# A Fourier-layer kernel: the column transform turned round, its table held still and the data streamed, and the finishing steps put in pairs

## The chip, the cores and the metric

One Trainium2 chip. The program runs on its 8 NeuronCores at once, each core on its own sixteen of the 128 images, without any exchange between cores. A core has a matrix engine (TensorE, in profiles PE, with its weight loads as PEld), VectorE (DVE), ScalarE (ACT), GpSimd (POOL), SyncE (SP, which here only issues DMAs), an SBUF of 128 partitions, and a PSUM of 8 banks, each with 512 fp32 words for every partition. TensorE alone writes matmul results, and only to PSUM. The metric is device time in microseconds (us), that of the slowest core.

## The reference

All data are fp32. Four spectral layers come first; an attention part and a mixture of experts on the 64 numbers per image row follow and are untouched.

```
x = coords @ fc0_w + fc0_b                    # 128 images, 64x64 points, 32 channels
for sw, cw, cb in four layers:
    x_ft = rfft2(x, norm='ortho')             # only 20x20 modes are used
    out  = einsum('bixy,ioxy->boxy', x_ft[:, :, :20, :20], sw)
    x1   = irfft2(out placed in zeros, norm='ortho')
    x2   = einsum('bchw,oc->bohw', x, cw) + cb
    x    = gelu(x1 + x2)
x = gelu(x @ fc1_w + fc1_b);  h = x @ fc2_w + fc2_b
...                                           # attention, layer norm, experts, layer norm
```

## The kernel before, in words

Everything is written out by hand: each engine has its own program, and `wait_ge` on semaphores orders them. One layer `l` passes through these stages on TensorE, in this order. An fp32 matmul of the program is carried out as two MATMULs, each with a weight load of its own; the counts in the profile are of those.

1. **Row transform** (L845). 32 steps of 8 matmuls, data as weights (64 columns), the table moving. ScalarE copies each step from PSUM to `Y` (L1023, semaphore `y_sb`).
2. **Column transform** (L850 to L873). Twelve steps `n`, four for each of three groups `tt` of eight row modes (the last group is half full). The data in `Y` are again the weights, in tiles of 128 rows by 64 columns, two tiles at a time (one in the last group), and the table `over_h` of 80 columns for real and imaginary input moves. VectorE copies each step from a ring of four PSUM banks to `F2` (L1116, `f2_sb`), and after each fourth step transposes that group in 32x32 blocks from SBUF to SBUF into `Xt` (L1122, `xt_sb`). In the first layer four `x0` matmul groups (L809), which ScalarE evacuates (L1011), stand between the steps.
3. **Mixing** (L897). 15 steps, a ring of four banks, `Xt` as weights of 32 columns, the spectral weights `W` moving; VectorE copies the results out (L1131, `s_sb`).
4. DMAs carry the mixed modes to `V` (L303).
5. **Inverse over rows**, `back_over_h(n)` (L913), 16 steps of two matmuls into a PSUM pair of banks (`Z_PAIRS`); VectorE transposes each pair into `ZS` (L1141, `z_dve`).
6. **Channel mixing**, `channels(m)` (L924), and **inverse over columns**, `finish(n)` (L938), which adds 32 small matmuls of 64 columns to the same banks (`OUT_PAIRS`); ScalarE applies the gelu and writes `x` (L1046, `x_ready`). `finish(n)` waits for its Z data (`z_dve`) and for `channels` (`c_ps`). `channels` waits until its banks have been read (`x_ready`).

The order of 5 and 6 is: `channels(0)`, `back_over_h` 0 to 7, and then for each `n` one `finish(n)`, one `back_over_h(8 + n)` as long as there is one, and after every odd `n` a `channels`. The results use three pairs of banks in turn, Z two, and after step 8 only one. GpSimd meanwhile spreads weights and folds `x` for the next layer.

## Time and profile before

| what | us |
|---|---|
| median of 3 runs | 600.35 (597.35 to 603.05) |
| the profiled execution | 598.21 |
| its span on the slowest core, core 7 | 596.2 |
| spans of the other cores | 586.4 to 592.8 |
| TensorE busy on core 7 | 510.7 |
| VectorE, ScalarE, GpSimd busy | 287.7, 223.4, 201.5 |

The profile is of one execution. A span runs from a core's first to its last instruction; 2.0 us of the execution's time lie outside it. A row of the timeline gives start and length in us, engine, line, operation, what it writes and reads, partitions (rows\*columns for TensorE) x elements, how many instructions were merged, and in brackets the idle time before them and who ended it ("issue": the engine waited for nothing that the profile shows). A row of a group gives the shape, the count, the busy time in us, the mean of one in ns, and the idle time before.

### The profile page before, as it was taken

Reading aid. Unit: us, or ns where it says so; the run is one execution under the profiler, and the core shown is the slowest. Engines: PE = TensorE matmul, PEld = TensorE weight load, DVE = VectorE, ACT = ScalarE, POOL = GpSimd, SP = SyncE. Lnnn points to the kernel's source line nnn. Section 1 sums busy time; section 2 is a strip of 40 time slices with the busy share of each in tenths; the row PEclk is TensorE's granted clock in tenths of the full one; section 3 lists DMA queues with packets and bytes.
Section 4 is the critical chain, followed back from the end, with each engine's and each line's share of the span. In section 5 each row is a group of like instructions: output and inputs, shape, how many; then the busy total and the mean of one; then the engine's idle time right before and its main releaser. Section 6 shows DMA issues by size and latency. Waiting matters only on the chain.

```text
span 596.2 us, 21386 instructions; the slowest of 8 cores (586.4 to 596.2 us)
## 1 busy us (share of the span) xinstructions
PE 510.7 (86%) x9965; PEld 337.8 (57%) x9965; DVE 287.7 (48%) x417; ACT 223.4 (37%) x326; POOL 201.5 (34%) x117
## 2 busy tenths in 40 slices
PE   7399997978899698889979988997997899986993
PEld 2388872535689454569935556993554422243562
DVE  0364377425466563645754464585540000277567
ACT  2034532324571013358001436700233577652442
POOL 1600420636935144874506397450000000233011
PEclk9599998679999879999975999996799899987997
DMA  5110014100001221000131100003300000000000
GB/s 118 27 51 2 3 25 143 55 5 3 9 3 25 71 87 47 3 9 3 25 97 60 47 3 8 4 24 110 134 4 3 2 1 0 1 0 0 1 1 18
DMA packets 8656, 18.42 MB, mean 31 GB/s; under 512 B 2232, under 2 KB 4408, under 8 KB 8440
## 3 DMA queue, kind: packets, MB, share of 16 engines
q1 hardware_dynamic: 6800, 16.10, 9.0%
q8 instruction: 78, 1.28, 0.9%
q10 hardware_dynamic: 1704, 0.96, 0.8%
q14 instruction: 10, 0.08, 0.0%
q0 software_dynamic: 64, 0.00, 0.0%
HBM read 10.24 MB, written 0.26 MB: 18 GB/s over the span
## 4 chain that ended last, share of the span: by engine, by line
PE 65%; DVE 20%; issue 7%; DMA 5%; ACT 3%; SPq 0%; ACTq 0%; DVEq 0%
PE ps L938 10%; PE ps L924 10%; PE ps L913 9%; PE ps L845 9%; PE ps L871 9%; PE ps L983 5%; DMA modes<-fc_b 3%; PE ps L969 3%; DVE modes L1131 3%; DVE modes L1141 2%; DVE arena L1073 2%; ACT arena L1046 2%; DMA arena<-modes 2%; DVE arena L1088 2%; DVE arena L1141 2%
## 5 line engine op out<-in xcount | busy, mean ns | idle before, releaser
L1046 ACT ACTIVATE arena<-ps,arena 128x1024 f32<-128x1024 f32 x64 | 70.3, 1114 | 188.8 <-PE ps L938 188.8
L280 POOL TENSOR_TENSOR arena<-arena 128x1024 f32<-128x1024 f32 (+1 forms) x52 | 83.3, 1634 | 165.0 <-DMA arena<-sw 89.0
L265 POOL TENSOR_TENSOR modes<-arena 128x1024 f32<-128x1024 f32 x42 | 98.3, 2377 | 52.4 <-ACT arena L1046 40.6
L1023 ACT ACTIVATE modes<-ps 128x320 f32<-128x320 f32 x128 | 61.1, 483 | 38.5 <-PE ps L845 30.9
L845 PE MATMUL ps<-arena 128*64 128x80 f32 x2048 | 72.9, 233 | 2.6 <-DVE arena L1088 2.0
L845 PEld LDWEIGHTS ps<-arena 128*64 128x64 f32 x2048 | 71.6, 138 | 4.1 <-DVE arena L1088 2.5
L1141 DVE STREAM_TRANSPOSE arena<-ps 128x1024 f32<-128x1024 f32 x32 | 40.0, 1250 | 69.0 <-PE ps L913 69.0
L924 PE MATMUL ps<-arena 64*64 64x512 f32 x512 | 67.0, 632 | 7.1 <-ACT arena L1046 4.7
L1088 DVE STREAM_TRANSPOSE arena<-modes 128x1024 f32<-128x1024 f32 x48 | 56.1, 1217 | 15.7 <-PE ps L938 8.0
L913 PE MATMUL ps<-arena 40*128 40x320 f32 x160 | 49.5, 741 | 13.8 <-DMA arena<-modes 9.2
L938 PEld LDWEIGHTS ps<-arena,modes 64*64 64x64 f32 x2048 | 40.6, 154 | 32.3 <-issue 21.1
L871 PEld LDWEIGHTS ps<-arena,modes 128*64 128x64 f32 x1280 | 53.6, 137 | 3.0 <-DVE arena L1116 2.3
L871 PE MATMUL ps<-arena,modes 128*64 128x80 f32 x1280 | 54.7, 233 | 0.0
L938 PE MATMUL ps<-arena,modes 64*64 64x64 f32 x2048 | 45.6, 244 | 8.1 <-issue 5.9
L1141 DVE STREAM_TRANSPOSE modes<-ps 128x1024 f32<-128x1024 f32 x32 | 38.8, 1238 | 26.1 <-PE ps L913 25.9
L938 PEld LDWEIGHTS ps<-arena 64*64 64x64 f32 x2048 | 33.9, 135 | 27.7 <-issue 23.4
L938 PE MATMUL ps<-arena 64*64 64x64 f32 x2048 | 36.4, 222 | 13.3 <-issue 10.2
L1116 DVE COPY arena<-ps 128x320 f32<-128x320 f32 (+1 forms) x48 | 22.7, 482 | 46.0 <-PE ps L871 46.0
L512 POOL TENSOR_TENSOR parts<-arena 128x512 fp32r<-128x512 f32 x2 | 2.5, 1263 | 116.7 <-DVE modes L1148 116.7
L913 PEld LDWEIGHTS ps<-arena 40*128 40x128 f32 x160 | 19.7, 284 | 37.9 <-issue 24.5
L924 PEld LDWEIGHTS ps<-arena 64*64 64x64 f32 x512 | 17.6, 138 | 37.6 <-issue 26.3
L1053 ACT ACTIVATE arena<-ps,arena 128x1024 f32<-128x1024 f32 x32 | 34.0, 1112 | 12.2 <-PE ps L983 12.1
(138 smaller groups left out, 516.9 us busy)
## 6 DMA issues: line engine op xcount, KB each, us to landing
arena<-sw SPq DMA_DIRECT2D x8, 640.0 KB, 5.3
arena<-modes SPq DMA_DIRECT2D x24, 100.0 KB
modes<-modes SPq DMA_DIRECT2D x24, 100.0 KB
arena<-tail_w SPq DMA_DIRECT2D x1, 1804.5 KB, 8.8
arena<-sw SPq DMA_DIRECT2D x4, 320.0 KB, 4.0
modes<-x SPq DMA_DIRECT2D x4, 256.0 KB
arena<-modes SPq DMA_DIRECT2D x16, 50.0 KB
arena<-modes ACTq DMA_DIRECT2D x8, 100.0 KB
```

Source lines behind the costliest of these rows:

```text
L265: ops.tensor_tensor(halves[e % 6].rearrange("p (h w) -> p h w", w=32), src[:, 0], src[:, 1], ALU.subtract if odd else ALU.add).then_inc(do ...
L280: nc.gpsimd.tensor_tensor(dst, src.to_broadcast([128, 8, Q, CH]), own.to_broadcast([128, 8, Q, CH]), ALU.mult).then_inc(w_spread, 1)
L845: m = mm(o[p:p + 64, :, odd], T[u % 2][:, c0 + p // 64:c0 + 128:2], over_w[:, 80 * odd:80 * odd + 80], start=True, stop=True)
L871: m = mm(bank(F2_RING[n % 4])[p:p + 64, 2 * KR * c:2 * KR * c + 2 * KR], Y[:, c0:c0 + 64], over_h[:, 2 * KR * ri:2 * KR * ri + 2 * KR], st ...
L913: m = mm(o, back_h[rows, :], V[g][rows, VW // 2 * oh:VW // 2 * oh + VW // 2], start=True, stop=True)
L924: ins = mm(bank8(OUT_PAIRS[(2 * m + i) % 3] + g)[cols], cw[rows, rows], xcols(2 * m + g, i)[rows], start=True, stop=False)
L938: m = mm(bank(OUT_PAIRS[n % 3] + g)[cols, 64 * h:64 * h + 64], ZS[o][q, z0:z0 + 127:2], back_w[q, q], start=False, stop=h == 7)
L1023: nc.scalar.activation(dst[:, :, :, 2 * u:2 * u + 2], src, ACT.Identity).then_inc(y_sb, 1)
L1046: nc.scalar.activation(dst, src, ACT.Gelu, bias=cb).then_inc(x_ready, 2)
L1053: nc.scalar.activation(gel[v % 4], pair, ACT.Gelu, bias=fc1_b).then_inc(g_sb, 1)
L1088: nc.vector.transpose(dst, src).then_inc(t_sb, 1)
L1141: nc.vector.transpose(dst, src).then_inc(z_dve, 1)
```

## The change

The column transform is turned round. The table `over_h` now has 20 columns for each of its parts and is the weight, in tiles of 64 rows by 32 columns (20 of them used); the data in `Y`, 256 columns at a time, move. `Y` is laid out anew for it (mode, channel, image), so that ScalarE writes runs of four words and not of two. There are six units `n` for twelve steps, each in a pair of PSUM banks, two pairs in turn; the two halves of the rows go to the two banks. VectorE transposes each unit straight from PSUM into one of six `Xt` buffers in two instructions (one for each of real and imaginary output); the twelve copies through `F2` are gone. The mixing reads its weights from there with a step of two words.

The finishing steps come in rounds of two: after six `back_over_h` comes `finish(0)`, then `back_over_h` 6 and 7 and `finish(1)`, and then rounds of two `back_over_h` (in the first four rounds), one `channels` and two `finish`. Z keeps two pairs throughout. The results have two pairs in the first five rounds and four pairs after.

```diff
-        Y_RING, F2_RING, S_RING, Z_PAIRS = (6, 7, 4, 5), (0, 1, 2, 3), (4, 5, 6, 7), (6, 4)
-        OUT_PAIRS = (0, 2, 4)
+        Y_RING, F2_PAIRS, S_RING, Z_PAIRS = (4, 5, 6, 7), (0, 2), (4, 5, 6, 7), (4, 6)
+        OUT_PAIRS = (0, 2) * 5 + (4, 6, 0, 2, 4, 6)
...
-                        if l and n == 2:
-                            pe.wait_ge(x_ready, l * 32 + 22)
+                        if l and n in (0, 2):
+                            pe.wait_ge(x_ready, l * 32 + 22 + n)
...
-                for n in range(12):
-                    tt, k = divmod(n, 4)
-                    M = 128 if tt < 2 else 64
-                    if tt == 0:
-                        pe.wait_ge(y_sb, l * 32 + 24 + 2 * (k + 1))
-                    if l == 0 and n in (2, 4, 6, 8):
...
-                        x0(n // 2 - 1)
...
-                    if n >= 4:
-                        pe.wait_ge(f2_sb, l * 12 + n - 3)
-                    for c in range(4):
+                for n in range(6):
+                    tt, k2 = divmod(n, 2)
+                    if n == 0:
+                        pe.wait_ge(y_sb, l * 32 + 32)
...
+                    if l == 0 and n in (1, 2, 3, 4):
+                        if n > 1:
+                            pe.wait_ge(x_ready, 4 * (n - 1))
+                        x0(n - 1)
+                    if n >= 2:
+                        pe.wait_ge(xt_sb, l * 6 + n - 1)
+                    for out_ri in range(2):
                         for ri in range(2):
-                            for p in range(0, M, 64):
...
+                            for q in range(4 if tt < 2 else 2):
+                                for e in range(2):
+                                    rows, t0, c0 = slice(64 * e, 64 * e + 64), MODES * (2 * ri + out_ri), (MODES * ri + 8 * tt + 2 * q + k2) * 256
+                                    m = mm(bank(F2_PAIRS[n % 2] + e)[32 * q:32 * q + MODES, 256 * out_ri:256 * out_ri + 256],
+                                           over_h[rows, t0:t0 + MODES], Y[rows, c0:c0 + 256], start=ri == 0, stop=ri == 1)
                     m.then_inc(f2_ps, 1)
...
-                for n in range(8):
+                for n in range(6):
                     back_over_h(n)
-                for n in range(16):
-                    finish(n)
-                    if n < 8:
-                        back_over_h(8 + n)
-                    if n % 2 and n < 15:
-                        channels(n // 2 + 1)
+                finish(0)
+                back_over_h(6)
+                back_over_h(7)
+                finish(1)
+                for n in range(1, 8):
+                    if n < 5:
+                        back_over_h(6 + 2 * n)
+                        back_over_h(7 + 2 * n)
+                    channels(n)
+                    finish(2 * n)
+                    finish(2 * n + 1)
...
+                for n in range(6):
+                    M = 128 if n < 4 else 64
+                    dve.wait_ge(f2_ps, l * 6 + n + 1)
+                    b = F2_PAIRS[n % 2]
+                    src = ps[0:M, b:b + 2, :].rearrange("p e (r c i) -> p r i c e", r=2, c=CH // 2)
+                    dst = Xt[n][0:M].rearrange("p (h r i e) -> p r i h e", r=2, i=G, e=2)
+                    for ri in range(2):
+                        m = nc.vector.transpose(dst[:, ri], src[:, ri])
+                    m.then_inc(xt_sb, 1)
```

`channels(m)` waits in rounds 1 to 4 for both gelus of the round before (`x_ready` 24 + 4m of its layer); before, for the first of them only.

What stands in a row, first on TensorE where the row transform ends and the column transform begins in the second layer (an output `64x80` is one of the old matmuls, `20x256` one of the new). Before:

```order
L845 MATMUL ps<-arena 64x2x40 x7
L871 MATMUL ps<-arena,modes 64x80 [waits x_ready,y_sb]
L871 MATMUL ps<-arena,modes 64x80 x15
L871 MATMUL ps<-arena,modes 64x80 [waits y_sb]
...
L871 MATMUL ps<-arena,modes 64x80 [waits f2_sb]
...
L871 MATMUL ps<-arena,modes 64x80 x7
L897 MATMUL ps<-arena 32x4x32 [waits w_spread,xt_sb]
```

Now, on the same engine and place:

```order
L844 MATMUL ps<-arena 64x2x40 x7
L869 MATMUL ps<-modes,arena 20x256 [waits x_ready,y_sb]
L869 MATMUL ps<-modes,arena 20x256 x63
L869 MATMUL ps<-modes,arena 20x256 [waits xt_sb]
L869 MATMUL ps<-modes,arena 20x256 x31
...
L869 MATMUL ps<-modes,arena 20x256 x15
L895 MATMUL ps<-arena 32x4x32 [waits w_spread,xt_sb]
```

The number of matmuls is the same, 160; the four waits for parts of `Y` became one for all of it, and the waits for a copy became waits for a transpose.

On VectorE, the same place, before (L1116 copies, L1122 transposes, L1131 empties the mixing's banks):

```order
L1116 COPY arena<-ps 128x40x8 [waits f2_ps] x4
L1122 STREAM_TRANSPOSE arena<-arena 128x40x16 [waits f2_sb]
L1122 STREAM_TRANSPOSE arena<-arena 128x40x16
...
L1116 COPY arena<-ps 64x40x8 [waits f2_ps] x3
L1122 STREAM_TRANSPOSE arena<-arena 64x40x16 [waits f2_sb]
L1122 STREAM_TRANSPOSE arena<-arena 64x40x16
L1131 COPY modes<-ps 128x32x8 [waits mix_ps,xt_sb]
```

Now:

```order
L1119 STREAM_TRANSPOSE arena<-ps 128x16x16x2 [waits f2_ps]
L1119 STREAM_TRANSPOSE arena<-ps 128x16x16x2
...
L1119 STREAM_TRANSPOSE arena<-ps 64x16x16x2 [waits f2_ps]
L1119 STREAM_TRANSPOSE arena<-ps 64x16x16x2
L1127 COPY modes<-ps 128x32x8 [waits mix_ps] x10
```

Twelve copies and six transposes became twelve transposes that read PSUM.

On TensorE in the finishing part of the second layer, one full round before (L938 is `finish`, L913 `back_over_h`, L924 `channels`):

```order
L938 MATMUL ps<-arena,modes 64x64 [waits c_ps,z_dve]
L938 MATMUL ps<-arena,modes 64x64 x31
L913 MATMUL ps<-modes,arena 128x16x20 [waits z_dve,v_loaded5]
L913 MATMUL ps<-modes,arena 128x16x20
L938 MATMUL ps<-arena,modes 64x64 [waits c_ps,z_dve]
L938 MATMUL ps<-arena,modes 64x64 x31
L913 MATMUL ps<-modes,arena 128x16x20 [waits z_dve,v_loaded5]
L913 MATMUL ps<-modes,arena 128x16x20
L924 MATMUL ps<-arena 64x512 [waits x_ready]
L924 MATMUL ps<-arena 64x512 x7
```

and now (L911 is `back_over_h`):

```order
L911 MATMUL ps<-modes,arena 128x16x20 [waits z_dve,v_loaded5]
L911 MATMUL ps<-modes,arena 128x16x20
L911 MATMUL ps<-modes,arena 128x16x20 [waits z_dve,v_loaded5]
L911 MATMUL ps<-modes,arena 128x16x20
L924 MATMUL ps<-arena 64x512 [waits x_ready]
L924 MATMUL ps<-arena 64x512 x7
L938 MATMUL ps<-arena,modes 64x64 [waits c_ps,z_dve]
L938 MATMUL ps<-arena,modes 64x64 x31
L938 MATMUL ps<-arena,modes 64x64 [waits c_ps,z_dve]
L938 MATMUL ps<-arena,modes 64x64 x31
```

The two `finish` of a round now stand next to each other, and so do the two `back_over_h`.

## Rows read from the trace of the kernel before

**Rows 1.** The page, parts 1 and 4: busy time by engine, and the chain.
```profile
PE 510.7 (86%) x9965; PEld 337.8 (57%) x9965; DVE 287.7 (48%) x417; ACT 223.4 (37%) x326; POOL 201.5 (34%) x117
...
PE 65%; DVE 20%; issue 7%; DMA 5%; ACT 3%; SPq 0%; ACTq 0%; DVEq 0%
```

**Rows 2.** Timeline of TensorE, third layer, column transform and mixing.
```profile
280.08 13.44 PE L871 MATMUL ps<-arena,modes 128*64 128x80 f32 x320
293.46 2.02 PE L897 MATMUL ps<-arena 128*32 128x128 f32 x64
296.25 4.25 PE L897 MATMUL ps<-arena 128*32 128x128 f32 x176 [0.77 <-DVE modes L1131]
```

**Rows 3.** Timeline of VectorE, same stretch.
```profile
281.41 0.49 DVE L1116 COPY arena<-ps 128x320 f32<-128x320 f32 x1 [5.86 <-PE ps L871]
282.52 0.49 DVE L1116 COPY arena<-ps 128x320 f32<-128x320 f32 x1 [0.61 <-PE ps L871]
...
294.08 1.56 DVE L1122 STREAM_TRANSPOSE arena<-arena 64x640 f32<-64x640 f32 x2
```

**Rows 4.** Timeline of ScalarE, third layer, the last copies of the row transform.
```profile
276.43 4.34 ACT L1023 ACTIVATE modes<-ps 128x320 f32<-128x320 f32 x8 [0.15 <-PE ps L845]
```

**Rows 5.** Groups by line and shape, whole execution.
```profile
L1141 DVE STREAM_TRANSPOSE arena<-ps 128x1024 f32<-128x1024 f32 x32 | 40.0, 1250 | 69.0 <-PE ps L913 69.0
...
L1131 DVE COPY modes<-ps 128x256 f32<-128x256 f32 x40 | 15.5, 421 | 0.3
...
L1122 DVE STREAM_TRANSPOSE arena<-arena 128x640 f32<-128x640 f32 x16 | 12.6, 824 | 0.3
...
L1011 ACT ACTIVATE arena<-ps 128x1024 f32<-128x1024 f32 x12 | 11.6, 1021 | 13.5 <-PE ps L809 13.5
...
L1131 DVE COPY modes<-ps 128x128 f32<-128x128 f32 x20 | 5.0, 291 | 1.0 <-PE ps L897 0.9
```

**Rows 6.** Timeline of TensorE, first layer, column transform.
```profile
62.20 2.38 PE L871 MATMUL ps<-arena,modes 128*64 128x80 f32 x64
64.51 1.14 PE L809 MATMUL ps<-modes,fc_parts 32*128 32x512 f32 x8
...
80.45 2.02 PE L897 MATMUL ps<-arena 128*32 128x128 f32 x64
```

**Rows 7.** Timeline of TensorE, third layer, finishing part.
```profile
313.32 2.72 PE L913 MATMUL ps<-arena 40*128 40x320 f32 x8 [0.15 <-DVE modes L1141]
...
319.26 1.99 PE L938 MATMUL ps<-arena,modes 64*64 64x64 f32 x64
...
322.55 3.66 PE L924 MATMUL ps<-arena 64*64 64x512 f32 x16
326.40 1.19 PE L938 MATMUL ps<-arena,modes 64*64 64x64 f32 x64 [0.19 <-PE ps L924]
327.52 0.81 PE L913 MATMUL ps<-modes,arena 40*128 40x320 f32 x4
...
332.64 1.19 PE L938 MATMUL ps<-arena,modes 64*64 64x64 f32 x64 [0.18 <-PE ps L924]
...
347.59 1.95 PE L924 MATMUL ps<-arena 64*64 64x512 f32 x16 [0.33 <-ACT arena L1046]
```

**Rows 8.** Stretch 305 to 316 us: busy times, then granted clock, DMA.
```profile
305.00:316.00 11.00, 10.47 (x36) 4.04 (x36) 8.70 (x7) 0.00 (x0) 0.00 (x0) 0.53 0.54 167
```

**Rows 9.** Timeline of TensorE, third layer, end of the finishing part.
```profile
358.72 0.35 PE L938 MATMUL ps<-arena 64*64 64x64 f32 x8 [1.85 <-issue]
...
360.97 1.78 PE L938 MATMUL ps<-arena 64*64 64x64 f32 x103 [0.18 <-PE ps L924]
364.49 0.63 PE L938 MATMUL ps<-arena 64*64 64x64 f32 x25 [1.74 <-issue]
```

**Rows 10.** Waits of TensorE: total us, times, longest.
```profile
PE ps L938 <- issue: 16.1, 11, 2.4
```

**Rows 11.** The page, part 3: queue, packets, MB, share.
```profile
q8 instruction: 78, 1.28, 0.9%
```

More of the change, by code:

```diff
@@ L93, in take @@
             return arena[:, top[0] - n:top[0]]
-        over_w, over_h, back_h, back_w = take(J * KR), take(4 * KR), take(128), take(128)
+        over_w, over_h, back_h, back_w = take(J * KR), take(2 * KR), take(128), take(128)
         cwb = take(129)
@@ L104, in build @@
         T = [take(TW), take(TW)]
-        F2 = T[0]
         gel = [T[0][:, 1024 * i:1024 * i + 1024] for i in range(4)]
-        Xt = take(3 * 1280 + 256)
+        XT = take(4096)
+        Xt = [XT[:, 1024 * i:1024 * i + 1024] for i in range(4)] + [T[0][:, 1024 * i:1024 * i + 1024] for i in range(2)]
         Z = arena[:, top[0] - 8192:top[0]]
@@ L138, in build @@
         quads = take(4)
-        idle = Xt[:, 0:512]
+        idle = XT[:, 0:512]
         zero, ones = take(1), take(1)
@@ L163, in build @@
         halves_sb, halves_dve, t_sb, y_ps, y_sb = (sem(n) for n in ("halves_sb", "halves_dve", "t_sb", "y_ps", "y_sb"))
-        f2_ps, f2_sb, xt_sb = sem("f2_ps"), sem("f2_sb"), sem("xt_sb")
+        f2_ps, xt_sb = sem("f2_ps"), sem("xt_sb")
         staged, w_spread, a_spread = [sem(f"staged{i}") for i in range(3)], sem("w_spread"), sem("a_spread")
@@ L287, in z_pair @@
         def z_pair(n):
-            return Z_PAIRS[n % 2 if n < 8 else 0]
+            return Z_PAIRS[n % 2]
         def z_turn(n):
@@ L878, in _ @@
                     P = 128 if tt < 2 else 64
-                    pe.wait_ge(xt_sb, l * 3 + tt + 1)
+                    pe.wait_ge(xt_sb, l * 6 + 2 * tt + 2)
                     if n in ACT_SPREADS:
@@ L923, in channels @@
                                 rows, cols = (slice(64 * b, 64 * b + 64) for b in (a, a ^ i))
-                                ins = mm(bank8(OUT_PAIRS[(2 * m + i) % 3] + g)[cols], cw[rows, rows],
+                                ins = mm(bank8(OUT_PAIRS[2 * m + i] + g)[cols], cw[rows, rows],
                                          xcols(2 * m + g, i)[rows], start=True, stop=False)
@@ L937, in finish @@
                                 q, cols = slice(64 * g, 64 * g + 64), slice(64 * a, 64 * a + 64)
-                                m = mm(bank(OUT_PAIRS[n % 3] + g)[cols, 64 * h:64 * h + 64],
+                                m = mm(bank(OUT_PAIRS[n] + g)[cols, 64 * h:64 * h + 64],
                                        ZS[o][q, z0:z0 + 127:2], back_w[q, q], start=False, stop=h == 7)
@@ L1105, in _ @@
                         turn(l, u, quarter)
-                for n in range(12):
-                    tt, k = divmod(n, 4)
-                    M = 128 if tt < 2 else 64
-                    if n == 8:
-                        dve.wait_ge(xt_sb, l * 3 + 1)
-                    dve.wait_ge(f2_ps, l * 12 + n + 1)
-                    c0 = tt % 2 * 1280
-                    dst = F2[0:M, c0:c0 + 1280].rearrange("p (k g c) -> p k g c", g=CH // 2, c=2)
-                    src = bank(F2_RING[n % 4])[0:M, 0:8 * KR].rearrange("p (g k c) -> p k g c", g=4, c=2)
-                    nc.vector.tensor_copy(dst[:, :, 4 * k:4 * k + 4], src).then_inc(f2_sb, 1)
-                    if k == 3:
-                        dve.wait_ge(f2_sb, l * 12 + n + 1)
-                        dst = Xt[0:M, tt * 1280:(tt + 1) * 1280].rearrange("p (x k r i) -> p r x k i",
-                                                                           x=MODES, k=2, r=2)
-                        for ri in range(2):
-                            m = nc.vector.transpose(dst[:, ri], F2[0:M, c0 + 640 * ri:c0 + 640 * ri + 640])
-                        m.then_inc(xt_sb, 1)
-                dve.wait_ge(xt_sb, l * 3 + 3)
+                for n in range(6):
[7 more added lines that the diff above has]
+                    m.then_inc(xt_sb, 1)
                 for n in range(15):
```

45 lines of the change are left out of this document (20 added, 25 removed).

## Prediction

> **What bounds the kernel now.** I read the busy times and the chain first, then the timelines of the four stages that the change touches, then the waits. TensorE bounds: it is busy for 86% of the span and carries 65% of the chain; VectorE stands at 48% [rows 1]. Work taken from VectorE is therefore worth only what TensorE waited for it, and TensorE's own time has to be looked at stage by stage.
>
> In the third layer the column transform takes from 280.08 to 293.46, 13.38 us [rows 2]. VectorE copies one step in 0.49 us and then waits 0.61 us for the next [rows 3], so here TensorE sets the pace: a step every 1.11 us. The row counts 320 records for twelve steps: eight of 32 and four of 16. If the steps of 16 took half the time, all would take 8.9 + 2.2 = 11.1 us; they take 13.4, twelve times 1.11. So two tiles do run at once where there are two, and a step is 16 passes of 80 columns one after the other, 69 ns a pass, 0.87 ns a column. The last four steps use half of what the others use. After it the mixing runs out of data for 0.77 us [rows 2], while VectorE still transposes [rows 3].
>
> In the finishing part the beginning is paced by VectorE: two `back_over_h` steps take 2.87 us, start to start about what two transposes of 1.25 us and their hand-over take [rows 5, 7], and TensorE runs at a granted clock of 0.53, its lower level [rows 8]; a `finish` takes 1.99 us there and a `channels` 3.66 us. Later, at the full clock, they take 1.19 and 1.95 us [rows 7]. The largest wait of `finish` ends with nothing that the trace shows, 16.1 us in 11 pieces [rows 10]. What it is can be counted: after the piece at 358.72 come 8, then 16 (`channels`), then 103 matmuls up to the next piece at 364.49, 127 [rows 9]; as many weight loads and the two waits make 256 instructions. The instruction queue of the page moved 78 packets and 1.28 MB, 16 KB each [rows 11], that is 256 instructions of 64 bytes. These stalls are TensorE waiting for its next block of program, where it eats instructions fastest: the small matmuls of `finish`.
>
> **The column transform.** A unit has 64 records (32 in the last group), eight tiles (four) at a time if all of them run together, so eight passes of 256 columns. At 0.87 ns a column a pass is 0.222 us and a unit 1.78 us; six make 10.7 us. In passes times columns the old form has 12 x 16 x 80 = 15,360, the new 6 x 8 x 256 = 12,288. Weight loads do not come in the way: a `finish` issues 64 loads and 64 matmuls in 1.12 us, start to start [rows 7], so 64 loads fit into 1.78 us. The first unit now waits for the whole of `Y`: ScalarE's last copies end at 280.77, where the first matmul started at 280.08 [rows 4, 2]; with the hand-over 0.75 us are lost. The copies themselves keep their size. So 11.4 us in place of 13.4: **−2.0 us a layer**.
>
> VectorE has two transposes of 512 elements a unit. From SBUF 640 elements took 824 ns, from PSUM 1024 took 1250 ns [rows 5]: 1.11 ns an element, so 512 are about 685 ns by that slope (an estimate; reads with a step of two banks are not among these rows). Two take 1.4 us, within a unit's 1.78. The third unit waits for the transposes of the first, which ran under the second: 1.4 and a hand-over of 0.14 is still inside 1.78, with little to spare. What VectorE owes at the end shrinks from a copy and two transposes, 0.49 + 1.56 [rows 3], to two transposes, 1.4, so the mixing's wait falls from 0.77 to about 0.15: **−0.6 us a layer**. Its weights with a step of two words I cost at nothing, from −0.2 to +0.5: loads run beside matmuls, and no row shows such a load.
>
> In the first layer the stage takes from 62.20 to 80.45, 18.25 us [rows 6]. Now 0.75 + 10.7, four `x0` groups of 1.1 each, and at three of them a wait: each needs the two ScalarE copies of the one before, 2 x 1.02 us [rows 5], while only a unit of 1.78 lies between, with hand-over about 0.5 each. 17.3 us, −0.9, and −0.6 in the mixing. Over four layers: 3 x −2.6 − 1.5 = **−9.2 us**.
>
> Whether the transposes go at that rate is where the Trainium skill speaks against the change. What the trace has is L1131: it reads PSUM in an order with steps, 256 elements in 421 ns and 128 in 291, 1.02 ns an element [rows 5], no more than the transposes. The skill's "Advanced Engine Details and Errata", section "PSUM Cachelines", holds that every two consecutive elements in PSUM should be contiguous, and here each neighbour lies in another bank; by that page VectorE would be slower in these units, which is the third rival; by this trace's only stepped read it would not.
>
> **The finishing steps.** Three edits pull in different directions. At the head `finish(1)` stands right behind `back_over_h(7)` and waits for its transpose, 1.25 and a hand-over of 0.15 [rows 5, 7]; before, an inverse step and a `finish` lay between. Queued behind it are the next inverse steps, so VectorE idles as well: +1.4 us. In a full round the old order took 326.40 to 332.64, 6.24 us [rows 7]: two `finish` of 1.12 start to start, a `channels` of 1.95 and its 0.18 drain, and 1.87 for two inverse steps, more than their work (2 x 0.81 less an overlap of 0.07 each, 1.48), because the second waits for its Z pair. In the new order the `channels` and two `finish` lie between one pair of inverse steps and the next, 4.4 us, enough for two transposes; a round is 1.48 + 2.13 + 2.24 = 5.85, −0.4 in each of three rounds. In the last three rounds a `channels` waited 0.33 for the gelu [rows 7]; with four pairs of banks it need not: −1.0. Together −0.8 us a layer.
>
> Against it stands the fetch. Two `finish` in a row are 256 instructions in 2.2 us, a whole block. Before, an inverse step and its wait, about 1.06 us, lay between the two and gave the fetch time; where a block's end falls into such a pair, that cover is gone, and the stall grows by as much. The last rounds before were already of this kind, and there the pieces were 1.74 and 1.85 us [rows 9]. Some three to four blocks a layer go through the finishing part, and I take one of them, **+1.0 us a layer**; the ends are 0 and +2.1 (two of them). The wait of `channels` for both gelus costs nothing as long as two inverse steps (1.5 us) stand ahead of it. So this part ends between −0.8 and +1.3 a layer, and I take +0.2: at worst a little, over four layers about **+0.8**, between −3 and +5.
>
> The sum is −9.2 + 0.8 = −8.4 us on the profiled 598.2, and the median of the runs lies 2.1 above that execution: 600.35 − 8.4 is **592 us**.
>
> **The rivals.**
> *The fetch costs nothing here.* If a block is asked for early enough, the order of the instructions does not matter to it, and the −0.8 a layer remains: 600.35 − 9.2 − 3.2 = 588, with the mixing's loads at their low end 587. Against it: the 16.1 us of `finish` [rows 10]. The Trainium skill's "Runtime: NRT & Kernel Launch", section "Instruction fetch mechanics", says that crossing a 16 KiB boundary is mostly hidden; this trace, with pieces of up to 2.4 us, does not agree.
> *The stalls grow by two rounds and more a layer.* Then the finishing part loses 2 us a layer, and 600.35 − 9.2 + 4 to 8 gives 595 to 599.
> *VectorE becomes the bound of the column transform.* The place is the wait of the third and later units for `xt_sb`. The stage breaks even where the unit is 2.1 us, that is at about 0.95 us a transpose, if the mixing's longer wait behind it is counted too. If the step between banks doubles the price to 1.37 us, a unit takes 2.85, the stage 0.75 + 2 x 1.8 + 4 x 2.85 = 15.7 or so, 2.3 more than now, and the mixing waits for two transposes of 1.37 after the last unit in place of 2.05 − 1.28 = 0.77, some 1.9 more: about +4.2 us a layer, **617 us**, slower. For it: every unit is read with a stride that no row shows. Against it: L1131.
> *Eight tiles do not run together.* If only four do, the first four units take 3.55 us each, the stage 0.75 + 14.2 + 3.6 = 18.5: +4.6 us a layer after the mixing's gain, 618 us. The point is a unit of 2.2 us. For it: the trace shows two tiles at once and never eight. Against it: nothing in the trace limits it to two.
>
> **How the numbers follow.** The forecast (588 to 596) has a chance of 0.55, the free fetch 0.13, the growing stalls 0.12, VectorE as the bound 0.14 (most of it, 0.09, near break-even around 600, since the price runs from the 0.69 of the slope to its double), the tiles 0.06. A measurement of this kernel can tell about 1%, 6 us: faster is below 594.3, slower above 606.4. Faster: 0.48 + 0.13 + 0.02 = 0.63. Within 1%: 0.07 + 0.10 + 0.09 = 0.26. Slower: 0.05 + 0.06 = 0.11. The range goes from 582 (fetch free, stage and mixing at their low ends) to 602 (break-even at VectorE with stalls); the two cases near 617 lie outside it.
>
> **What the changed profile would show.** The column transform's rows six units about 1.78 us apart, after a gap of 0.7 on ScalarE; its transposes at a mean of about 690 ns, not 950; the mixing's 0.77 us gone; rounds of the finishing part 5.8 us apart where no stall falls in; `finish` waiting about 20 us in all for nothing shown. If the units are apart by 2.1 us or more, the waits tell which rival it is: on `xt_sb` it is VectorE, on nothing the tiles. The forecast is wrong at the fetch term if that sum stays at 16 us or goes beyond 24.

## The result, and the profile of the changed kernel

| kernel | median of its runs, us | ratio to before (95% interval) |
|---|---|---|
| before | 600.2 | 1 |
| changed | 591.15 (588.98 to 592.66) | 0.9856 (0.9818 to 0.9894) |

9 us faster; the profiled execution took 588.98 us, its slowest core 586.5. Here and below a time is the median of all runs of a kernel, and a ratio, with its 95% interval, leaves out the runs that a lower clock of one die had slowed. The page and the chain, to set beside [rows 1]:

```profile
PE 502.7 (86%) x9965; PEld 312.0 (53%) x9965; DVE 276.9 (47%) x393; ACT 217.0 (37%) x326; POOL 201.6 (34%) x117
...
PE 63%; DVE 18%; issue 7%; ACT 5%; DMA 5%; SPq 1%; ACTq 0%; DVEq 0%
```

TensorE still bounds. The timeline of TensorE in the third layer, column transform and mixing, answers to [rows 2]:

```profile
279.62 10.55 PE L869 MATMUL ps<-modes,arena 64*20 64x256 f32 x320 [0.54 <-ACT modes L1028]
290.10 6.16 PE L895 MATMUL ps<-arena 128*32 128x128 f32 x240
```

VectorE in the same stretch (compare [rows 3]), and its groups by shape:

```profile
281.67 1.31 DVE L1119 STREAM_TRANSPOSE arena<-ps 128x512 f32<-128x512 f32 x2 [7.30 <-PE ps L869]
283.40 1.31 DVE L1119 STREAM_TRANSPOSE arena<-ps 128x512 f32<-128x512 f32 x2 [0.41 <-PE ps L869]
285.12 1.31 DVE L1119 STREAM_TRANSPOSE arena<-ps 128x512 f32<-128x512 f32 x2 [0.41 <-PE ps L869]
```
```profile
L1119 DVE STREAM_TRANSPOSE arena<-ps 128x512 f32<-128x512 f32 x32 | 21.0, 696 | 40.6 <-PE ps L869 40.6
```

10.5 us stand where 13.4 stood, a unit comes every 1.73 us, VectorE waits 0.41 us for each, and the mixing no longer waits. The stage is as it was forecast. The waits of TensorE on the slowest core, beside [rows 10]:

```profile
PE ps L938 <- issue: 14.2, 7, 3.9
...
PE ps L911 <- DMA arena<-modes: 10.7, 4, 3.5
PE ps L938 <- DVE modes L1137: 6.0, 4, 1.8
...
PE ps L844 <- DVE arena L1093: 2.3, 3, 1.7
PE ps L895 <- issue: 2.2, 4, 0.8
```

The 6.0 us are new: `finish(1)` waiting for its transpose. So are most of the 2.2 us of the mixing (0.4 before). In the third layer's finishing part (compare [rows 7]) that wait, the rounds and a stall at the end look like this:

```profile
315.36 1.20 PE L938 MATMUL ps<-arena,modes 64*64 64x64 f32 x64 [1.78 <-DVE modes L1137]
316.48 2.50 PE L911 MATMUL ps<-arena 40*128 40x320 f32 x8
318.92 3.69 PE L924 MATMUL ps<-arena 64*64 64x512 f32 x16
...
328.61 2.15 PE L938 MATMUL ps<-arena,modes 64*64 64x64 f32 x128 [0.18 <-PE ps L924]
330.69 1.35 PE L911 MATMUL ps<-modes,arena 40*128 40x320 f32 x8
332.09 1.95 PE L924 MATMUL ps<-arena 64*64 64x512 f32 x16
334.21 2.15 PE L938 MATMUL ps<-arena,modes 64*64 64x64 f32 x128 [0.18 <-PE ps L924]
...
359.05 0.59 PE L938 MATMUL ps<-arena 64*64 64x64 f32 x23 [1.73 <-issue]
```

A round is 334.21 − 328.61 = 5.60 us, where it was 6.24.

One table leads through what follows. It is worked out from the traces, for each kernel: the time from the first matmul of a stage to the first of the next, summed over the four layers, mean of the eight cores. "Head" is from the first inverse step to the second `channels`, "rounds" from there to the end of the layer's last matmul. "Half clock" is how long the granted clock stood at its lower level (1.2 GHz, not 2.4) inside all of these.

| us | row transf. | column | mixing | ch. 0, wait V | head | rounds | sum | half clock |
|---|---|---|---|---|---|---|---|---|
| before | 81.0 | 58.4 | 35.6 | 16.7 | 67.4 | 168.0 | 427.0 | 65 |
| changed | 85.2 | 47.8 | 34.7 | 17.5 | 72.0 | 162.0 | 419.1 | 85 |
| column transform alone | 83.8 | 47.8 | 34.9 | 17.4 | 68.4 | 172.6 | 424.8 | 72 |
| finishing part alone | 83.0 | 58.4 | 35.5 | 16.6 | 71.6 | 159.6 | 424.7 | 80 |
| before, with idle instructions | 84.2 | 58.4 | 37.5 | 16.1 | 65.7 | 158.4 | 420.2 | 59 |
| column alone, with them | 86.7 | 47.8 | 37.1 | 17.5 | 68.2 | 160.1 | 417.4 | 72 |
| changed, with them | 91.1 | 47.8 | 36.6 | 18.2 | 71.0 | 152.6 | 417.2 | 86 |
| changed, head in old order | 86.1 | 47.8 | 34.7 | 17.2 | 70.7 | 156.9 | 413.3 | 73 |
| changed, late `channels` ahead | 94.7 | 47.9 | 34.6 | 17.4 | 72.1 | 146.9 | 413.6 | 86 |

From before to changed: −10.6 in the column stage and −1.0 in the mixing; +4.2 in the row transform, whose end now holds the wait for `Y` (0.71 us a layer on every core, 2.8 in all, by the starts of its last matmul and the next); +0.8 before `V`; +4.6 in the head; −6.0 in the rounds. Sum −7.9.

### The profile page after: what moved, and what is told of

Its sections match the earlier page's. It is cut to its first block, busy times and chain, and to the rows that moved or that the text cites. A ratio compares the mean times of both kernels' runs of the same rounds, so it can differ in the third digit from the quotient of the medians.

```text
span 586.5 us, 21350 instructions; the slowest of 8 cores (577.4 to 586.5 us)
## 1 busy us (share of the span) xinstructions
PE 502.7 (86%) x9965; PEld 312.0 (53%) x9965; DVE 276.9 (47%) x393; ACT 217.0 (37%) x326; POOL 201.6 (34%) x117
## 4 chain that ended last, share of the span: by engine, by line
PE 63%; DVE 18%; issue 7%; ACT 5%; DMA 5%; SPq 1%; ACTq 0%; DVEq 0%
PE ps L938 12%; PE ps L924 11%; PE ps L844 9%; PE ps L911 7%; PE ps L869 6%; PE ps L988 5%; ACT arena L1051 4%; DMA modes<-fc_b 3%; PE ps L974 3%; DVE modes L1127 3%; DVE modes L1137 2%; DMA arena<-modes 2%; DVE arena L1078 2%; DVE arena L1093 2%; PE ps L808 2%
## 5 line engine op out<-in xcount | busy, mean ns | idle before, releaser
L1051 ACT ACTIVATE arena<-ps,arena 128x1024 f32<-128x1024 f32 x64 | 69.1, 1113 | 188.2 <-PE ps L938 188.2
L264 POOL TENSOR_TENSOR modes<-arena 128x1024 f32<-128x1024 f32 x42 | 98.4, 2384 | 45.2 <-ACT arena L1051 33.4
L924 PE MATMUL ps<-arena 64*64 64x512 f32 x512 | 74.5, 667 | 3.8 <-issue 1.7
L1028 ACT ACTIVATE modes<-ps 128x320 f32<-128x320 f32 x128 | 55.7, 438 | 45.2 <-PE ps L844 32.4
L1137 DVE STREAM_TRANSPOSE arena<-ps 128x1024 f32<-128x1024 f32 x32 | 38.1, 1229 | 67.1 <-PE ps L911 67.1
L911 PE MATMUL ps<-arena 40*128 40x320 f32 x160 | 48.8, 733 | 13.1 <-DMA arena<-modes 10.7
L938 PEld LDWEIGHTS ps<-arena,modes 64*64 64x64 f32 x2048 | 38.8, 155 | 32.6 <-DVE modes L1137 12.9
L1119 DVE STREAM_TRANSPOSE arena<-ps 128x512 f32<-128x512 f32 (+1 forms) x48 | 31.5, 693 | 45.2 <-PE ps L869 45.2
L938 PE MATMUL ps<-arena,modes 64*64 64x64 f32 x2048 | 41.7, 243 | 12.1 <-DVE modes L1137 6.0
L938 PEld LDWEIGHTS ps<-arena 64*64 64x64 f32 x2048 | 33.9, 135 | 27.8 <-issue 23.5
L938 PE MATMUL ps<-arena 64*64 64x64 f32 x2048 | 36.7, 222 | 13.1 <-issue 10.3
L869 PE MATMUL ps<-modes,arena 64*20 64x256 f32 x1280 | 43.1, 377 | 2.1 <-ACT modes L1028 2.1
L924 PEld LDWEIGHTS ps<-arena 64*64 64x64 f32 x512 | 20.1, 145 | 38.2 <-issue 29.6
L911 PEld LDWEIGHTS ps<-arena 40*128 40x128 f32 x160 | 20.5, 288 | 34.9 <-issue 18.8
L1058 ACT ACTIVATE arena<-ps,arena 128x1024 f32<-128x1024 f32 x32 | 34.0, 1112 | 12.2 <-PE ps L988 12.0
L869 PEld LDWEIGHTS ps<-modes,arena 64*20 64x20 f32 x1280 | 25.1, 96 | 19.9 <-issue 3.2
```

The source lines that it names most:

```text
L264: ops.tensor_tensor(halves[e % 6].rearrange("p (h w) -> p h w", w=32), src[:, 0], src[:, 1], ALU.subtract if odd else ALU.add).then_inc(do ...
L869: m = mm(bank(F2_PAIRS[n % 2] + e)[32 * q:32 * q + MODES, 256 * out_ri:256 * out_ri + 256], over_h[rows, t0:t0 + MODES], Y[rows, c0:c0 + 2 ...
L911: m = mm(o, back_h[rows, :], V[g][rows, VW // 2 * oh:VW // 2 * oh + VW // 2], start=True, stop=True)
L924: ins = mm(bank8(OUT_PAIRS[2 * m + i] + g)[cols], cw[rows, rows], xcols(2 * m + g, i)[rows], start=True, stop=False)
L938: m = mm(bank(OUT_PAIRS[n] + g)[cols, 64 * h:64 * h + 64], ZS[o][q, z0:z0 + 127:2], back_w[q, q], start=False, stop=h == 7)
L1028: nc.scalar.activation(dst[:, 2 * k:2 * k + 2, :, 4 * u:4 * u + 4], src, ACT.Identity).then_inc(y_sb, 1)
```

## The experiments

**The two halves of the change alone.** The first run has the new column transform with the old finishing part, its banks and waits; the second is the opposite:

```diff
-                for n in range(6):
+                for n in range(8):
                     back_over_h(n)
-                finish(0)
-                back_over_h(6)
-                back_over_h(7)
-                finish(1)
...
+                for n in range(16):
+                    finish(n)
+                    if n < 8:
+                        back_over_h(8 + n)
+                    if n % 2 and n < 15:
+                        channels(n // 2 + 1)
```

Expected of the first:

> The new column transform alone: the finishing part, its banks and its waits are those of the kernel before. Theory (the gain is the column transform's, the finishing part is worth about nothing): 590 to 594 us, ratio to before 0.984 to 0.990, and per layer the same 10.5 us of column transform and 6.1 of mixing as in the changed kernel. Rival (the pairing of the finishing steps carries the gain, and the column transform's is given back to the wait for Y, the DMA to V and the fold of x): 596 to 600 us, ratio over 0.993.

Expected of the second:

> The finishing order in rounds of two alone, with its banks and waits, on the old column transform. Theory: the rounds themselves are shorter (5.6 for 6.24 us and 4.07 for 4.60), but the head waits 1.5 us a layer for a transpose and the blocks of program come later, so that the sum is near nothing: 597 to 602 us, ratio 0.995 to 1.003. Rival: 591 to 595 us, ratio under 0.99.

Measured: column transform alone 597.53 us, ratio 0.9973 (0.9928 to 1.0018), not told apart from no change; finishing part alone 594.87 us, 0.9925 (0.9900 to 0.9951). The theory fell in both. The column stage is 10.6 us shorter in the first run too, and the rounds behind it, with no edit in them, are 4.6 us longer. The program's stalls there had not become fewer: on the slowest core of that run

```profile
PE ps L936 <- issue: 17.4, 12, 2.3
```

against 16.1 in [rows 10]; in the mean of the eight cores they went from 14.1 to 17.5. So either the blocks of program ended in worse places, or something else takes back what the stage gives.

**Where the blocks end.** That these stalls belong to the blocks can be counted. Number TensorE's matmuls, weight loads and waits in the order of their starts, from 0: every wait of `finish` and `channels` of over 0.25 us that nothing shown ends, on all eight cores, stands before number 187 or 188 of a run of 256. There are 93 of them in the kernel before, 73 in the changed one and 99 in the column transform alone. The last has 20,151 instructions where the kernel before has 20,155, so its blocks end at nearly the same matmuls; worse places are not what lengthened its stalls, and what did stays open.

To move every end by half a block without touching the work, 128 instructions were put at TensorE's start, where it waits some 11 to 12 us anyway:

```diff
+            for n in range(32):
+                mm(bank(1)[0:64, 0:64], idle[0:64, 0:64], idle[0:64, 0:64], start=True, stop=True)
             pe.wait_ge(fc0_negated, 1)
```

in the column transform alone,

> The new column transform alone, as in the run before, and 32 small idle matmuls (128 instructions) at TensorE's start, inside the 11 us in which it waits there: the work is the same, but every block of program of 256 instructions now ends half a block earlier in the layers. Theory (the 8 us that the column transform saved in its own stage were given back in the finishing part because blocks ended in worse places and the clock fell behind the stalls): the stalls of finish move to other instructions and their sum changes by 4 us or more from 17.5, and the time with it: 589 to 594 us or 600 to 604. Rival (what was given back does not hang on where the blocks end): 596 to 599 us as without the idle matmuls, with about the same sum of stalls.

in the changed kernel,

> The changed kernel with the same 128 idle instructions at TensorE's start. Theory of the block's place: the sum of the stalls of finish changes by 4 us or more from 13, and the time by as much, to 585 to 588 or 594 to 597 us. Rival: 590 to 593 us.

and, as the control, in the kernel before:

> The kernel before, with the 128 idle instructions at TensorE's start and nothing else; it is the control of the run of the column transform alone with them (588.9 us, where without them it took 597.5). If the half block helps the old finishing order whatever the column transform is, this kernel is also 6 to 9 us faster, 591 to 595 us, and the column transform is worth 2 to 5 us in either place of the blocks. If the blocks ended well in the kernel before and badly only after the column transform was changed, it stays at 597 to 602 us, and the column transform is worth about 11 us where the blocks end well.

Measured: 588.9 us, 0.9808 (0.9752 to 0.9863); 589.91 us, 0.9820 (0.9776 to 0.9863); 589.81 us, 0.9843 (0.9807 to 0.9879). The last is the surprise of the study: the kernel before, with 128 idle instructions and nothing else, is as fast as the changed one. The waits of `finish` on the slowest core of the control (there it is line 940):

```profile
PE ps L940 <- issue: 8.2, 7, 1.8
```

The mean over the cores went from 14.1 to 9.3 us, and the rounds from 168.0 to 158.4. The 56 of over 0.25 us still stand before number 187 or 188, with the 128 counted in. Of the 9.6 us half are these stalls; that the rest follows on them is likely and not shown. The first expectation is met (stalls 17.5 to 9.1, 8.6 us faster); but the control shows that the half block helps the old finishing part as much whatever the column transform is. With the blocks in either place the column transform alone is worth about the same: 0.9973 beside 1, and 0.9808 beside 0.9843, some 2 us each (2.2 and 2.8 by the table), and by the intervals neither can be told from nothing. So the rounds' +4.6 is not what swallows it: with the same idle instructions in both (rows five and six of the table) the column stage gives 10.6 and the mixing 0.4; the row transform takes 2.5, the wait for `V` 1.4, head and rounds 4.2. In the changed kernel the half block cuts the stalls of `finish` from 13 to 8 us and shortens the rounds by 9.4 us as well, but 5.9 of them reappear in the row transform, where TensorE now waits longer for the transposed sums of `x` (why is said below, at the late rounds), 1.9 in the mixing. The time stays: the theory of that run had the stalls right and the time wrong.

This says something of the whole change. With the idle instructions in both kernels the changed one takes 589.91 us and the one before 589.81, 0.9820 and 0.9843 with intervals that overlap: no difference that these runs can tell. The finishing part's gain is gone there too (589.91 beside 588.9 with the column transform alone). The 9 us of the result are there with the blocks in one place and not in the other.

The layers tell what head and rounds lose. Stretches of the finishing part in layers 2 to 4 on core 3, first the control, then the column transform alone, both with the idle instructions. The columns are the stretch, its length, busy times, then the granted clock:

```profile
193.50:256.30 62.80, 53.84 (x1219) 29.96 (x1218) 29.31 (x25) 16.24 (x15) 32.83 (x16) 0.84 0.17 50
297.30:356.80 59.50, 50.02 (x1222) 28.63 (x1220) 29.19 (x25) 16.25 (x15) 32.59 (x15) 0.91 0.17 52
399.60:459.10 59.50, 50.69 (x1225) 29.06 (x1218) 19.99 (x18) 16.14 (x15) 0.00 (x0) 0.89 0.19 63
```
```profile
192.80:253.30 60.50, 50.44 (x1224) 28.54 (x1218) 29.35 (x26) 16.20 (x15) 33.08 (x16) 0.92 0.20 51
291.50:354.40 62.90, 54.83 (x1221) 30.23 (x1218) 29.68 (x25) 16.17 (x15) 32.60 (x15) 0.84 0.19 50
393.60:455.90 62.30, 54.12 (x1221) 30.33 (x1219) 19.84 (x18) 16.15 (x15) 0.00 (x0) 0.84 0.22 60
```

The same work takes 59.5 to 60.5 us at 0.89 to 0.92 and 62.3 to 62.9 at 0.84. In the mean of eight cores, from the control to the column transform, half clock in the finishing part (from the first inverse step) and length of the whole layer: second layer 19.2 to 13.5 us and 101.7 to 96.9; third 13.2 to 20.0 and 101.8 to 101.9; fourth 13.6 to 19.6 and 101.0 to 100.7. Where the clock stood low for less, the layer kept its whole gain and more; where it stood low 6 to 7 us longer, the gain was gone. In each of these layers TensorE had waited for `V` and then gone at VectorE's pace through the inverse steps before the clock came back. Why it came back sooner in one layer and later in the others these runs do not settle.

**The price of the units.** Two runs turn the loops around the matmuls of a unit, with the same matmuls in them:

```diff
-                    for out_ri in range(2):
-                        for ri in range(2):
-                            for q in range(4 if tt < 2 else 2):
-                                for e in range(2):
+                    for e in range(2):
+                        for out_ri in range(2):
+                            for ri in range(2):
+                                for q in range(4 if tt < 2 else 2):
```

> The changed kernel with the loops of the column transform turned, so that the 32 matmuls of one half of the rows come first and then those of the other; a unit has the same matmuls, but no more than four different tiles in a row. Theory (all eight tiles of a unit run at the same time, since they differ in rows or columns): a unit takes about 3.5 us in place of 1.75 in the first four, and the stage about 18 us in place of 10.5, the time 618 to 624 us. Rival (four run at a time in either order): 10.5 us, no change.

In the other the order is q, e, out_ri, ri, one tile after the other:

> The changed kernel with the loops of the column transform turned so that the eight records of one tile come in a row, then those of the next; the work is the same. Theory of the prediction (a pass costs 0.87 ns a column, whatever it is): 64 passes of 0.222 us, 12.5 to 14.2 us in each of the first four units, a stage of 62 to 71 us and a time of 800 us or more. Rival (a pass has a fixed part of about 38 ns, which passes in other tiles cover, and 0.39 ns a column, from 69 ns for 80 columns before and 138 ns for 256 with four tiles in turn): 64 passes of 0.138 us, 7.7 to 8.8 us a unit, a stage of 39 to 44 us and a time of 705 to 730 us.

Measured: 600.81 us and 691.57 us; the stage takes 13.3 and 36.3 us a layer. Both theories of both runs missed. On TensorE in the third layer of the first:

```profile
280.91 13.34 PE L869 MATMUL ps<-modes,arena 64*20 64x256 f32 x320 [0.54 <-ACT modes L1028]
```

and of the second:

```profile
328.35 36.35 PE L869 MATMUL ps<-modes,arena 64*20 64x256 f32 x320 [0.53 <-ACT modes L1028]
```

The starts of single records say more. In the changed kernel eight records start within 51 ns, and the next eight 216 ns after the first: 0.84 ns a column, as forecast, and eight do run at once. Tile after tile, two start together and the next two 216 ns later: the price of a pass is the same with little beside it, so there is no fixed part that other tiles cover. How many run together is what the order of the loops sets: on average two in that run, some six in the other (64 x 0.216 / 2.21 us a unit). Which records those are stays open: if they start in the program's order, most pairs in the run tile after tile belong to one tile, which neither theory allows.

The third of these takes the alternation between banks out of the transposes:

```diff
-                    src = ps[0:M, b:b + 2, :].rearrange("p e (r c i) -> p r i c e", r=2, c=CH // 2)
-                    dst = Xt[n][0:M].rearrange("p (h r i e) -> p r i h e", r=2, i=G, e=2)
+                    src = ps[0:M, b:b + 2, :].rearrange("p e (r f) -> p r e f", r=2)
+                    dst = Xt[n][0:M].rearrange("p (r e f) -> p r e f", r=2, e=2)
```

> The changed kernel with the transposes of the column transform reading each bank's 256 words in a row and writing them in a row, not alternating between two banks 512 words apart and writing with steps; the modes land in other places of Xt, so the result of the layer is not the reference's. If alternating costs (the rule on contiguous pairs), the mean of one transpose falls from about 655 ns to 560 or less. If the price hangs on the count of elements alone, it stays within 640 to 670 ns.

```profile
L1119 DVE STREAM_TRANSPOSE arena<-ps 128x512 f32<-128x512 f32 x32 | 21.0, 696 | 40.6 <-PE ps L869 40.6
```

696 ns in both kernels (the 655 in the expectation was half of a merged row and too low). The order in which VectorE reads PSUM costs nothing here; the time was 589.85 us in one run. The Trainium skill's "Advanced Engine Details and Errata", section "PSUM Cachelines", asks for contiguous pairs; this measurement does not bear that out for these transposes.

**The head and the late rounds.** First the old order of the head, inside the new rounds:

```diff
-                for n in range(6):
+                for n in range(8):
                     back_over_h(n)
                 finish(0)
-                back_over_h(6)
-                back_over_h(7)
+                back_over_h(8)
                 finish(1)
+                back_over_h(9)
                 for n in range(1, 8):
-                    if n < 5:
+                    if 1 < n < 5:
```

> The changed kernel with the head of the finishing part in the old order: eight inverse steps, then finish, inverse step, finish, inverse step, and only then the rounds of two. Theory (what the head lost is the wait of the second finish for the transpose of the step just ahead of it, 1.4 to 1.8 us in each of four layers): that wait is gone, 585 to 588 us, ratio to before 0.976 to 0.981. Rival (VectorE paces the head in either order, and the wait only moves to the inverse steps): 590 to 592 us, no change against the changed kernel.

Then the last `channels` ahead of the finishes that stand before theirs:

```diff
...
+                pe.wait_ge(z_dve, l * 16 + 16)
+                channels(5)
+                finish(9)
+                finish(10)
+                channels(6)
+                finish(11)
+                finish(12)
+                channels(7)
+                finish(13)
+                finish(14)
+                finish(15)
```

> The changed kernel with the channel mixing of the last three rounds moved ahead by one or two finishes, so that a finish there no longer waits for the mixing right in front of it and TensorE's sequencer can run on into the finishes while the mixing is still computed. Nothing else changes; the count of instructions is the same but for one wait a layer. Theory (the stalls with nothing shown come late because the sequencer stands at that wait when it should ask for the next block of program): the waits of finish on nothing shown fall from about 13 us to 4 to 8, and with the drain of 0.18 us at three places a layer 581 to 586 us, ratio 0.970 to 0.977. Rival (the block simply takes longer to arrive than two finishes take to be used up, wherever the wait stands): the stalls stay at 11 to 14 us, 588 to 591 us.

Measured: 585.98 us, 0.9764 (0.9717 to 0.9811), and 585.24 us, 0.9766 (0.9724 to 0.9809). The first came out in size, but not in its place: the wait of `finish(1)` is gone, yet the head is only 1.3 us shorter, as the rival has it: VectorE paces it in either order. 5.2 us come from the rounds behind it, where the clock stood low for 9.1 us in place of 18.1; the stalls of `finish` stayed, 12.8 us for 12.9. In the late rounds the times came out as the theory said: the stalls of `finish` fell from 12.9 to 7.2 us in the mean of the cores, and the rounds lost 15 us. The blocks end at the same counts (20,155 instructions for 20,151), which speaks for the theory's reason, that TensorE's sequencer no longer stands at the wait for `channels` when it comes to the end of a block; no run tests that reason by itself. 9.5 of the 15 us went to the row transform. On the slowest core:

```profile
PE ps L844 <- DVE arena L1104: 9.4, 3, 3.5
PE ps L938 <- issue: 8.7, 6, 3.5
```

VectorE's transposes (L1104) stand there behind two sums of VectorE's own (L264), which wait for the layer's last gelu, and GpSimd's run of ten sums now lasts into those two. First VectorE and GpSimd in this run, then VectorE in the changed kernel, whose GpSimd was done at 263.02:

```profile
255.19 6.02 DVE L264 TENSOR_TENSOR modes<-arena 128x1024 f32<-128x1024 f32 x2 [4.11 <-ACT arena L1062]
261.13 7.99 DVE L1104 STREAM_TRANSPOSE arena<-modes 128x1024 f32<-128x1024 f32 x7
```
```profile
235.75 24.37 POOL L264 TENSOR_TENSOR modes<-arena 128x1024 f32<-128x1024 f32 x10 [6.27 <-ACT arena L1062]
```
```profile
261.70 3.53 DVE L264 TENSOR_TENSOR modes<-arena 128x1024 f32<-128x1024 f32 x2 [6.70 <-ACT arena L1051]
```

In both kernels the two sums begin 1.4 us after the row transform begins (mean of layers 2 to 4, eight cores). They take 4.0 us in the changed kernel, 2.0 of them beside GpSimd's, and 6.3 here, 4.8 of them beside it; in this run such a sum takes 1.21 us while GpSimd stands still, and 2.9 on average when it works all the while. With TensorE's longer wait the granted clock fell as well: 8.1 us at the lower level in the row transform, where it had not been low at all.

**Both, and the next bound.** The combination, and the combination with two of GpSimd's sums on VectorE:

```diff
-        DVE_FOLDS = (12, 13)
+        DVE_FOLDS = (6, 7, 12, 13)
...
+                        for q in (6, 7):
+                            half_sums(dve, nc.vector, l, q, halves_dve)
                         dve.wait_ge(o_ps, (l - 1) * 32 + 24)
```

> The changed kernel with both of the orders that were tried alone: the head in the old order, and the channel mixing of the last rounds ahead of the finishes. Theory (two separate waits of TensorE): their gains add, 591 - 5 - 6 = 578 to 582 us, ratio to before 0.963 to 0.970. Rival (GpSimd's sums of image columns for the next layer now end last: with the late rounds alone the row transform's wait for them had grown from 2.8 to 8.8 us): the row transform waits for another 4 to 6 us and the time stays at 583 to 586.

> The combination, and two more of the sixteen sums a layer for the next row transform on VectorE in place of GpSimd (3.0 us each there, 2.4 on GpSimd). Theory (GpSimd's run of ten sums, 24.4 us without a break, ends last before the row transform's second half): the row transform's wait falls by 3 us a layer or more, 3 layers, 4 to 8 us faster than the combination. Rival (VectorE has no time for it: it is a chain of transposes there, and two sums of 3.0 us push them out): no gain or 2 to 6 us slower than the combination.

Measured: 580.94 us, 0.9656 (0.9614 to 0.9697), and **572.59 us**, 0.9522 (0.9481 to 0.9563), better than both kernels. The combination came out within its theory's range, although its row transform takes 96.0 us where the changed kernel's takes 85.2, as the rival has it. The last is 8 us faster again, the upper end of its theory: GpSimd's run is shorter, VectorE's two last sums take 4.0 us and no longer 6.5, and TensorE's wait for them is back to what it was:

```profile
PE ps L938 <- issue: 9.0, 6, 2.5
PE ps L844 <- DVE arena L1105: 2.5, 3, 1.0
```

None of the four kernels of this and the previous part was run with the idle instructions; how much of their gains depends on the place of the blocks is open.

## Why the prediction came out, and where it was wrong

The time was forecast at 592 and measured at 591. That is not because its parts held: the column transform was put at −9.2 us and gains some 2 alone, the finishing part at +0.8 with ends at −3 and +5 and is worth −4.5 alone. Two errors of some 6 us cancelled, and that was luck. It was luck as well that the kernels were compared with the blocks where they lay: with 128 idle instructions in both, the time did not move.

*The column stage* was right: 10.5 us where 10.7 were forecast, a transpose 696 ns where 685, the mixing's wait gone. The wait for `Y` cost 0.71 us where 0.75 were put. The price of a pass stood too, though the forecast took it from passes with two tiles and had no row for eight.

*The first layer's −1.5 us* failed. The stage there is 1.95 us shorter, and the row transform's end takes 0.7 of it. Then the mixing arrives sooner at weights that come no sooner. GpSimd spreads the last four sets one a microsecond, as soon as their DMA is there; TensorE's last steps of the mixing keep that pace:

```profile
83.87 4.03 POOL L279 TENSOR_TENSOR arena<-arena 128x512 f32<-128x512 f32 x4 [13.70 <-DMA arena<-sw]
```

The kernel before, on the same core, had them at the same time:

```profile
83.90 4.03 POOL L280 TENSOR_TENSOR arena<-arena 128x512 f32<-128x512 f32 x4 [13.71 <-DMA arena<-sw]
```

TensorE's last steps in the changed kernel:

```profile
85.01 0.45 PE L895 MATMUL ps<-arena 64*32 64x64 f32 x16 [0.81 <-issue]
86.01 0.69 PE L895 MATMUL ps<-arena 64*32 64x64 f32 x32 [0.55 <-issue]
87.00 0.46 PE L895 MATMUL ps<-arena 64*32 64x64 f32 x16 [0.30 <-issue]
88.00 0.68 PE L895 MATMUL ps<-arena 64*32 64x64 f32 x16 [0.54 <-issue]
```

In this stretch with its gaps the granted clock fell to its lower level on that core, and the `x0` matmuls behind it, which the table counts with the mixing, took longer (same core; the kernel before, then the changed one):

```profile
88.41 2.00 PE L809 MATMUL ps<-modes,fc_parts 32*128 32x512 f32 x16
```
```profile
88.61 3.26 PE L808 MATMUL ps<-modes,fc_parts 32*128 32x512 f32 x16
```

In the mean of the cores the half clock in this stage went from 0.4 to 3.8 us. The mixing of that layer grew from 14.7 to 16.4 us, 1.0 of it up to its last own matmul and 0.6 behind it, and the forecast had it 0.6 shorter. It had asked what ends last in the column stage, and not what the next stage waits for once it begins earlier.

*The other layers' −2.6 us* are there at the end of the mixing and are partly spent behind it: 0.1 to 0.4 us a layer in the wait for `V` (table: 0.8 in all). In the column transform alone the rounds behind take 4.6 us more, with stalls of `finish` 3.4 us longer and 10.9 us of half clock in place of 7.0; why these grow is open. The prediction counted the low clock as given. Its time went from 65 to 85 us in the changed kernel.

*The head's +1.4 us* a layer measured 1.15. *The rounds* were under-sized: 5.60 us where 5.85 were forecast, and the last ones 4.07 for 4.60 where 0.33 were put: 3 x 0.6 + 3 x 0.5 = 3.4 us a layer in place of 2.2. Two finishes in a row take 2.08 us start to start, not twice 1.12.

*The fetch's +1.0 us* a layer failed as a sum: the stalls of `finish` and `channels` together are 14.7 us before and 14.6 after, in the mean of the cores. It was right that they are the program's blocks, and the count to 256 and the runs with 128 idle instructions show it. But their sum did not follow how many finishes stand in a row: a stall hangs on where each block ends and, it seems, on what the sequencer waits for there. Between the second and the fourth `channels` of layers 2 to 4 it nearly vanished; in the first layer it grew to 3.86 us, and the clock fell a second time behind it, so that the next `channels` took 3.69 us and not 1.95:

```profile
125.06 0.34 PE L938 MATMUL ps<-arena,modes 64*64 64x64 f32 x4 [3.86 <-issue]
...
127.77 3.69 PE L924 MATMUL ps<-arena 64*64 64x512 f32 x16
```

Of the rivals, VectorE as the bound and tiles that do not run together are excluded by the rows above, stalls that grow by two rounds a layer by their sum. A fetch that costs nothing is excluded by the control: the place of the blocks alone moved the kernel by 1.6%.

## What to carry to other kernels

A stage that becomes shorter pays only as far as the next stage's inputs were early: before an edit is priced, look at what each later stage waits for, and by how much it was early. On an engine with thousands of short instructions, run both kernels with half a block of idle ones at the start as well; a gain of 1 to 2% that goes away there, as this one does, belongs to the place of the blocks. An engine off the critical path sets waits too: when TensorE's rounds became shorter, GpSimd's sums came to run beside VectorE's, and TensorE waited for those. And a wait that an engine's sequencer reaches well before a dense run of small instructions can be moved ahead of other work; here the stalls fell from 12.9 to 7.2 us with it, probably because the next block is asked for while that work still runs.

## What the runs showed of the hardware

128 idle instructions at the start of TensorE's program made an otherwise unchanged kernel 10 us faster (0.9843). The Trainium skill's "Runtime: NRT & Kernel Launch", section "Instruction fetch mechanics", calls the crossing of a block's boundary mostly hidden; here single crossings cost up to 3.9 us, each of those of `finish` and `channels` over 0.25 us at the same place of a block of 256 instructions. A sum of 1024 words a partition takes VectorE 1.21 us while GpSimd stands still; beside GpSimd's work it took 2.9 us on average in the run with the late rounds and 1.9 in the last. Matmuls of 64 rows by 20 columns, 256 wide, run eight at a time, 216 ns for the eight; turned into an order tile after tile the same ones ran two at a time. A transpose of 512 words a partition costs VectorE 696 ns from PSUM, whether it reads in a row or alternates between two banks.
